# A mixture-of-experts kernel's last layer: the order of VectorE's and ScalarE's steps within one group of tokens is changed

### What is the reference?

```python
h = h + _L1_ffn_ref(_layernorm(h, axis=-1), L1_ffn_W1, ..., L1_ffn_bd)

def _L1_ffn_ref(x, W1, b1, Wg, bg, Wd, bd):
    xf = x.reshape(-1, orig_shape[-1])            # 12288 tokens of 64
    H = gelu(xf @ W1 + b1)                        # hidden, 256 wide
    probs = softmax(H @ Wg + bg, axis=-1)         # 8 experts
    assign = argmax(probs, axis=-1)
    out = zeros_like(xf)
    for e in range(8):
        y = H @ Wd[e] + bd[e]
        out = out + where((assign == e)[:, None], probs[:, e:e+1] * y, 0.0)
    return out
```

### What was edited?

In the last layer's body, `choose` of the previous group's third tile still comes first on VectorE, but what stood ahead of it at the end of the body before is cut in two: of the five operations behind `pick(g, q, 0)`, `exponentials` (three) now comes before that pick, and `probability` (two) runs in the next body, behind `choose` and a low half. The low halves move too: the second half of group g is now made in body g itself, the first half of group g+1 ahead of `choose(g, 0)`. On ScalarE the marks of the third tile come ahead of the first GELU, and each rounding follows its own GELU. On TensorE, `down` waits for each half where it needs it, instead of for both low halves at its first third. `RUN` holds the first and last body and the bounds of the hardware loop, which now starts at body 5 instead of 3.

```diff
--- before.py
+++ after.py
@@ -1299,7 +1299,7 @@
         turned_at = lambda t: ps_up[t % 2][:, GT:GT + 128]
         CHOICE = 3
         SHARE = 5
-        RUN = (-1, NG + 1, 3, NG - 2)
+        RUN = (-1, NG + 1, 5, NG - 2)
 
         with nc.Block() as block:
             @block.sync
@@ -1358,11 +1358,15 @@
                                          start=False, stop=True).then_inc(upped, 1)
 
                 def down(g, q, t, edge, third):
-                    if third == 0:
-                        if t == 0:
-                            pe.wait_ge(low, (g + 1) * HC)
-                        if at_least(edge, 0, 1):
-                            pe.wait_ge(picked, g * NT + t - 2)
+                    if t == 0:
+                        if third == 0:
+                            pe.wait_ge(high, g * HC + 1)
+                        if third == 1:
+                            pe.wait_ge(high, g * HC + 2)
+                        if third:
+                            pe.wait_ge(low, g * HC + third)
+                    if third == 0 and at_least(edge, 0, 1):
+                        pe.wait_ge(picked, g * NT + t - 2)
                     for i in (2 * third, 2 * third + 1):
                         c, factor = i // 3, i % 3
                         tokens = slice(c * GT + t * 128, c * GT + (t + 1) * 128)
@@ -1455,25 +1459,22 @@
                         act.wait_ge(activated, (g + 1) * HC + (c + 1))
                         nc.scalar.activation(cols(hh[1 - q], c), cols(hidden, c), ACT.Copy).then_inc(high, 1)
 
-                    if ahead:
-                        unit(g, 0, edge)
                     if mid:
                         mark_below(g - 1, 2, before)
                     if ahead:
+                        unit(g, 0, edge)
+                        if at_least(edge, -1, 2):
+                            act.wait_ge(scored, g * NT)
+                        round_unit(0)
                         unit(g, 1, edge)
                     if mid:
                         copy_marks(g - 1, 2, before)
                     if ahead:
-                        if at_least(edge, -1, 2):
-                            act.wait_ge(scored, g * NT)
-                        round_unit(0)
+                        round_unit(1)
                     if edge == 0:
                         act.wait_ge(marks_cleared, 3 * NT)
                     if main:
                         mark_below(g, 0, edge)
-                    if ahead:
-                        round_unit(1)
-                    if main:
                         copy_marks(g, 0, edge)
                     if mid:
                         act.wait_ge(less_ready, g)
@@ -1519,14 +1520,18 @@
                             "p s (c e) -> p s c e", e=NE),
                         axis=AX_X, op=ALU.max).then_inc(picked, 1)
 
-                def probability(g, q, edge):
+                def exponentials(g, edge):
                     dve.wait_ge(warped, g + 1)
+                    if at_least(edge, 0, 1):
+                        dve.wait_ge(share_step, g * SHARE)
                     nc.vector.tensor_scalar(inverse[:, :], warp[:, :], -1.0, 1.0, ALU.mult,
                                             ALU.add).then_inc(share_step, 1)
                     dve.wait_ge(share_step, g * SHARE + 1)
                     nc.vector.reciprocal(inverse[:, :], inverse[:, :]).then_inc(share_step, 1)
                     dve.wait_ge(share_step, g * SHARE + 2)
                     nc.vector.tensor_reduce(total[:, :], v3(inverse), axis=AX_X, op=ALU.add).then_inc(share_step, 1)
+
+                def probability(g, q, edge):
                     dve.wait_ge(share_step, g * SHARE + 3)
                     nc.vector.tensor_scalar(total[:, :], total[:, :], 2.0, float(-NE), ALU.mult,
                                             ALU.add).then_inc(share_step, 1)
@@ -1540,23 +1545,26 @@
                     before = None if edge is None else edge - 1
                     if mid:
                         choose(g - 1, 2, before)
+                    if main:
+                        rest(g, q, 1)
+                    if within(edge, 2):
+                        probability(g - 2, q, None if edge is None else edge - 2)
+                    if mid:
                         pick(g - 1, 1 - q, 1, before)
+                    if ahead:
+                        rest(g + 1, 1 - q, 0)
                     if edge == 0:
                         dve.wait_ge(marks_cleared, 3 * NT)
                     if main:
                         choose(g, 0, edge)
                     if mid:
                         pick(g - 1, 1 - q, 2, before)
-                    if ahead:
-                        rest(g + 1, 1 - q, 0)
                     if main:
                         choose(g, 1, edge)
-                    if ahead:
-                        rest(g + 1, 1 - q, 1)
+                    if mid:
+                        exponentials(g - 1, before)
                     if main:
                         pick(g, q, 0, edge)
-                    if mid:
-                        probability(g - 1, 1 - q, before)
                 run_bodies(dve, body, *RUN)
```

### What does the profiler show before the change?

How to read it: one execution, slowest core, us unless ns; L and a number is a source line. 1 busy time by engine, 2 the same in 40 slices (tenths; PEclk the granted TensorE clock), 3 DMA queues, 4 the chain that set the end, 5 groups by cost and what they waited for, 6 DMA issues and landing times. The chain is left out here.

```text
span 989.0 us, 19714 instructions
## 1 busy us (share of the span) xinstructions
PE 817.9 (83%) x5464; PEld 588.1 (59%) x5464; DVE 639.7 (65%) x1476; ACT 445.8 (45%) x997; POOL 232.4 (24%) x333
## 2 busy tenths in 40 slices
PE   5992164662299999966999999999996999999996
PEld 5651163552277777742454454454444999999996
DVE  0128878996557777762555555555554777777776
ACT  0003403441155555533556556556554555555553
POOL 4105905761002222220111111111111121121222
PEclk9997575555599999986999999999998999999998
DMA  9637101121001111112222222222220011111111
GB/s 165 126 85 146 24 1 49 80 89 40 34 9 46 45 44 43 44 45 72 65 73 62 57 72 63 56 72 63 56 58 18 18 28 28 32 24 32 32 24 32
DMA packets 108962, 53.18 MB, mean 54 GB/s; under 512 B 90145, under 2 KB 105397, under 8 KB 108934
## 3 DMA queue, kind: packets, MB, share of 16 engines
q1 hardware_dynamic: 101332, 50.70, 20.9%
q10 hardware_dynamic: 7090, 2.11, 1.3%
q0 software_dynamic: 512, 0.02, 0.0%
HBM read 30.99 MB, written 15.52 MB: 47 GB/s over the span
## 5 line engine op out<-in xcount | busy, mean ns | idle before, releaser
L108 POOL TENSOR_TENSOR ln_variance<-ln_power,norm_consts 96x4 f32<-96x4 f32 (+2 forms) x88 | 26.2, 298 | 499.4 <-DVE ln_power L102 499.4
L111 POOL TENSOR_TENSOR ln_rstd<-ln_variance,norm_consts 96x4 f32<-96x4 f32 (+2 forms) x88 | 127.9, 1454 | 6.9
L1166 ACT ACTIVATE attn<-at_scores 96x768 f32<-96x768 f32 x128 | 96.4, 802 | 38.2 <-PE at_scores L1090 38.2
L919 ACT ACTIVATE hidden<-ex_up,up_bias 128x384 f32<-128x384 f32 x128 | 73.9, 579 | 74.3 <-PE ex_up L878 56.6
L1090 PE MATMUL at_scores<-xm,x_scored 64*96 64x384 f32 x512 | 99.5, 507 | 3.6 <-issue 3.0
L1204 DVE COPY xm<-at_xm 128x384 f32<-128x384 f32 x64 | 35.7, 557 | 102.0 <-PE at_xm L1076 102.0
L952 DVE TENSOR_TENSOR gated<-hidden,ex_gate 128x384 f32<-128x384 f32 x128 | 70.1, 552 | 42.2 <-ACT hidden L919 20.9
L1097 PE MATMUL at_ax<-attn,x_tokens 96*64 96x384 f32 x512 | 95.3, 493 | 0.0
L1208 DVE COPY attn_x<-at_ax 128x384 f32<-128x384 f32 x128 | 70.7, 555 | 34.6 <-PE at_ax L1097 31.2
L1372 PE MATMUL la_y<-down_low,hidden_high 128*128 128x256 f32 (+1 forms) x384 | 83.0, 298 | 0.0
L1372 PE MATMUL la_y<-down_high,hidden_high 128*128 128x256 f32 (+1 forms) x384 | 77.9, 285 | 0.4 <-DVE hidden_low L1492 0.3
(11 more groups left out here) (160 smaller groups left out, 1659.2 us busy)
## 6 DMA issues: line engine op xcount, KB each, us to landing
xs<-ln_stack SPq DMA_DIRECT2D x16, 384.0 KB, 2.6
x_projected<-xt_dram SPq DMA_DIRECT2D x64, 96.0 KB, 2.4
x_scored<-xt_dram SPq DMA_DIRECT2D x64, 96.0 KB, 2.4
image<-in_x SPq DMA_DIRECT2D x8, 441.0 KB
xn_dram<-ln_out SPq DMA_DIRECT2D x32, 96.0 KB, 1.7
xt_dram<-ln_turned SPq DMA_DIRECT2D x64, 48.0 KB, 2.0
x_tokens<-xn_dram SPq DMA_DIRECT2D x32, 96.0 KB, 2.1
h_dram<-h SPq DMA_DIRECT2D x32, 96.0 KB, 2.0
```

The lines of the kernel that those rows point to most:

```text
L111: nc.gpsimd.tensor_tensor(L.rstd[q][:, :], L.variance[q][:, :], consts[0][:, 0:L.nb], ALU.pow).then_inc(L.rstd_ready, 1)
L919: nc.scalar.activation(cols(hidden, c), ps_up[c % 2][:, 0:GT], ACT.Gelu, bias=P["up_bias"][:, c:c + 1]).then_inc(activated, 1)
L1166: nc.scalar.activation(attn[b][:, :].rearrange("p (s n) -> p s n", s=2), ps_s[b % 2][0:T, :].rearrange("p (s n) -> p s n", s=2)[:, :, 0:CH ...
```

### How fast was the old version?

| what | value |
|---|---|
| device time, median of 3 | 991.09 us |
| profiled execution, its own time | 990.84 us |
| span of that execution | 989.0 us |
| TensorE (PE) busy over the span | 817.9 us (83%) |
| VectorE (DVE) busy | 639.7 us (65%) |
| ScalarE (ACT) busy | 445.8 us (45%) |
| GpSimd (POOL) busy | 232.4 us (24%) |

### What happened to the run time?

Run time went down by 1.2%.

The kernel after takes 978.88 us (median of four runs, 976.62 to 979.67), against 990.44 us for the kernel before on the same chip (four runs, 989.29 to 992.79): a ratio of 0.9876, 95% interval 0.9851 to 0.9902, or 11.6 us less. The profiled execution has a span of 976.6 us, against 989.0 us.

A forecast was written before the change was run, and what follows sets the result against it. The prediction took TensorE, busy 96.87 of 100 us, to bound the last layer. Of at most 0.21 us in each of 31 bodies, about 6.5 us, part would come back, so it took 5 us off: 986 us, range 981 to 993.

The forecast's parts named there:

- TensorE's wait for the third tile's marks bounds the place.: Last layer: TensorE sets the time and waits up to 0.5 us for the third tile's marks, late because VectorE's choice is.
- The choice comes 0.5 to 0.7 us sooner, which is enough.: VectorE: with two probability steps and the pick's place out of the way, the choice gains more than the longest 0.5 us wait.
- It can give at most 0.21 us in each of 31 bodies, about 6.5 us.: Last layer's bodies: upper bound on the gain, from TensorE's missing 3.13 us in 100 us holding about 15 bodies.
- the term of 0.21 us a body: TensorE in the last layer: its missing 3.13 us per 100 us, shared over about 15 bodies.
- The pace of 6.64 us a body: Last layer: time from one VectorE choice to the same choice in the next body, giving about 15 bodies per 100 us.
- Part of it will come back: Marks' copy behind the second half's 0.56 us GELU and a rounding; second tile's pick behind a low half and two steps.
- The choice still starts behind 0.40 us of issue in the first body of each loop turn, some 0.1 us of new waiting.: VectorE at the loop's turn: 0.40 us of issue ahead of the choice was expected to add some 0.1 us of waiting.
- The strongest way to end slower, both new orders binding in every body.: Marks' copy and second tile's pick each hold TensorE about 0.2 us a body: 997 us; chance of over 0.3% slower 0.16.

### Why was the prediction right in its mechanism and wrong in its size?

The main cause of the 11.6 us: in the kernel before, five probability steps on VectorE stood ahead of the third tile's choice of its expert, so the marks made from it reached TensorE late, for 30 of the last layer's 32 groups. With two of these steps put behind the choice, and the hardware loop starting two bodies later as this needs, the kernel took 980.4 us instead of 991.7 (ratio 0.9886, interval 0.9869 to 0.9904); the later loop start alone gave 990.9 us, no gain that shows. The split of the five steps as the change makes it, three ahead of the first tile's pick and two behind the choice, took 980.6 us with nothing else of the change but the loop start.

- **TensorE's wait for the third tile's marks bounds the place.** Right. After the change this wait is gone from the loop, and its bodies fell from 6.81 to 6.40 us.
- **The choice comes 0.5 to 0.7 us sooner, which is enough.** The direction was right and the amount too small: it starts 0.1 to 0.4 us after the body's first product instead of 1.17 and 1.48 us. Part of that was worth nothing that shows: with the choice at 0.97 us in the kernel that only defers the two steps, TensorE waited 0.04 us for these marks, and the kernel was as fast as with the whole split.
- **"It can give at most 0.21 us in each of 31 bodies, about 6.5 us."** This bound on the gain is the step that failed: the term of 0.21 us a body was too small. It was the idle time that the window shows for TensorE, 3.13 us in 100. It is not the wait. A pair of the products around the marks' turning is recorded with a duration of 0.40 us while the next pair starts 0.24 us later, so the first 0.16 us or so of a wait hides behind recorded busy time. By starts, the marks' turning came 0.45 us and 0.77 us behind the pair ahead in the two bodies of a loop turn, where the ordinary pitch is 0.23 us: waits of 0.22 and 0.54 us, 0.38 us in the mean, and one of the two had no idle time beside it. The measured saving was 0.41 us a loop body. In the 100 us that the bound was read from, the delays by starts add up to 5.3 us. Over the trace they are 11.2 us in 29 bodies and 1.8 us in the last one, 13.0 us in all; 0.8 us of the last one is still there after. The timeline held all of these starts before the change. The pace of 6.64 us a body was a small misreading beside it: it runs from a choice after the loop's turn to one without it, and the loop's bodies take 6.81 us in the mean.
- The Trainium skill bears on this with its page "Perfetto Trace Analysis" (sections "Tensor Engine Instruction (MATMUL, LD_WEIGHTS)" and "Identifying the Most-Contended Engine"): the end of a TensorE instruction is estimated by the profiler, and matmul busy time is a poor measure of headroom where the share of weight loading is a better one. The trace agrees, though weight loading too moves by less than the bodies: between 800 and 900 us weight loading was busy 92.31 us before and 97.00 us after, a step of 4.7 points, where matmul busy time moved by 3.0 and the bodies shortened by 6%.
- **"Part of it will come back" at the marks' copy and at the second tile's pick.** It did not. In the window of 100 us after the change TensorE is idle for 0.10 us, and the third tile's marks are turned at the ordinary pitch. In one body the copy ended at 887.46 us and its product started at 887.87 us; the pick ended at 887.21 us and the tile's products started at 887.63 us. There was room of 0.4 us at both places. What did come back was of another kind: one late store of an output cost about 1.6 us by starts.
- **The choice still starts behind 0.40 us of issue in the first body of each loop turn, some 0.1 us of new waiting.** It does not: the 0.69 us pick now is the last operation before the loop turns, and no issue time shows ahead of the choice. This did not pay by itself. With all five steps ahead of the pick, so that the issue time is hidden too, the kernel took 993.8 us against 991.7: the marks came in time, but the pick came late and held TensorE's first products by 0.4 to 0.5 us a body.
- **The strongest way to end slower, both new orders binding in every body.** It did not happen with the change as made. With the five steps put back ahead of the choice and the rest of the change left in, the kernel did take 1001.1 us, but mostly by other waits: at one seam the GELU behind the late marks, which TensorE also waits for, held the turning by 0.24 us and the first tile's marks came 0.28 us late, while the marks' copy held TensorE by 0.08 us. With ScalarE's marks ahead of the GELU as the only change it took 998.5 us.

What stays open is how much ScalarE's order, the low halves' places and TensorE's finer waits add on top of the split. The whole change and the split alone differ by 0.0018 in their ratios, less than either interval's half width, and by 0.05 us a body in the traces; no run had these parts one by one beside the split. Why stores land late in some bodies is open as well. Of the 12.4 us between the two spans, 1.1 us lies ahead of the last layer, in code that is the same; the last layer began at 759.1 to 760.8 us in all these kernels, so that is not put down to the change.

### What carries over to other kernels?

Measure TensorE's wait by the distance between starts, against the same pair of instructions where nothing is late, and not by the idle time beside it. On an engine that serves a bottleneck, put work whose result is needed only later behind the operation that the bottleneck waits for: two operations of 0.2 us, moved behind the choice, were worth 11 us of 991. And move an operation to the front of an in-order engine only when its input is there: the same ScalarE order, as the only change, cost 7.6 us while the choice was late (in the trace about half of it in one body with a late store), and the kernel after has it without any wait that shows.

### What did the runs show of the hardware?

- VectorE loses time at the hardware loop's turn: in the kernel before, 0.40 us of issue stands ahead of the choice in every second body, 13 times for the 13 turns between 14 passes, when a reciprocal of 0.18 us precedes it. With the loop starting at body 5 it is 0.3 us. With the 0.69 us pick in the reciprocal's place no such gap is seen ahead of the choice.
- The written-out bodies 1 and 2 of the kernel before took 6.23 and 6.26 us, its loop bodies 6.81 us. That is not what writing out is worth: in these two the choice comes 0.11 and 0.91 us after the body's start and TensorE does not wait. Written out as well, bodies 3 and 4 took 6.33 and 6.87 us, and the total stayed (990.89 against 990.94 us).
- Stores of the output land late now and then. One wait of a pick for a store of 1.2 to 2.0 us was seen in the loop in five of the eight traces: 1.97 us in the kernel after, 1.67 with the loop bounds alone, 1.68 with ScalarE's marks first, 1.72 with the five steps back, 1.21 with two steps deferred. Each went through to TensorE, and those bodies took 7.48 to 10.37 us.
